# One score mask term instead of three, a reordered opening, and expert tiles that start from five routed rounds

**Trace summary.** One profiled execution on the slowest core, in us unless ns is written; L12 is line 12 of the kernel. 1 busy time (PEld: TensorE's weight loads), 2 busy tenths in 40 slices (PEclk: granted clock), 3 DMA queues, 4 the chain that ended last, 5 costly groups with the idle time before them and its releaser, 6 DMA issues.

```text
span 381.6 us, 11565 instructions
## 1 busy us (share of the span) xinstructions
PE 311.9 (82%) x3720; PEld 253.8 (67%) x3720; DVE 254.1 (67%) x755; ACT 232.9 (61%) x566; POOL 234.2 (61%) x385
## 2 busy tenths in 40 slices
PE   1739689798989979797987089899999999998940
PEld 0215366575657656575765089889999999998930
DVE  5736379878888888798868736685545555556652
ACT  1332378578788888887887046556666666666520
POOL 6644155533586887857567786577877665666550
PEclk9955589999999999999999579999999999999995
DMA  7669873546573553522021486565976767669846
GB/s 181 119 190 167 247 183 102 153 64 182 145 197 107 153 168 108 161 80 75 19 77 37 111 244 206 173 209 164 272 235 197 242 196 215 205 167 354 266 119 192
DMA packets 62282, 63.74 MB, mean 167 GB/s; under 512 B 14157, under 2 KB 46308, under 8 KB 62064
## 3 DMA queue, kind: packets, MB, share of 16 engines
q1 hardware_dynamic: 55168, 50.59, 49.1%
q0 software_dynamic: 4320, 8.47, 6.4%
q10 hardware_dynamic: 2736, 3.94, 3.3%
HBM read 37.65 MB, written 11.88 MB: 130 GB/s over the span
## 4 chain that ended last, share of the span: by engine, by line
PE 41%; POOL 22%; issue 15%; DVE 8%; SPq 6%; DMA 4%; ACT 2%; DVEq 1%; POOLq 0%; ACTq 0%
PE sexp L1254 16%; PE smax L1245 14%; POOL dispatch_d L708 12%; SPq L450 5%; DVE shift L1325 3%; PE smax L1050 2%; PE tail L1094 2%; POOL rstd L668 2%; DMA mask_cols<-mask_t_dram 1%; DMA stacks<-result_d 1%; POOL qpart L625 1%; POOL shift L632 1%; POOL xq L620 1%; DVE stats L1297 1%; ACT probs L992 1%
## 5 line engine op out<-in xcount | busy, mean ns | idle before, releaser
L1325 DVE TENSOR_REDUCE shift<-smax 128x4 f32<-128x512 f32 x128 | 87.0, 684 | 37.1 <-PE smax L1050 36.1
L794 POOL DMA_INDIRECT result_d<-y_out,stacks x71 | 70.7, 996 | 31.0 <-issue 29.2
L708 POOL DMA_INDIRECT dispatch_d<-rows_out,row_i x64 | 63.7, 996 | 34.1 <-DVE rows_out L1454 16.8
L879 ACT ACTIVATE probs<-sexp 128x512 f32<-128x512 f32 x128 | 74.2, 592 | 12.7 <-PE sexp L1058 11.7
L1254 PE MATMUL sexp<-w_sb,probs 128*128 x568 | 76.3, 277 | 3.9 <-ACT probs L992 3.7
L1245 PE MATMUL smax<-probs,w_ring 128*128 128x128 f32 x568 | 77.7, 281 | 1.9 <-ACT probs L988 1.0
L1784 DVE TENSOR_TENSOR probs<-smax,b_cols 128x512 f32<-128x512 f32 x71 | 49.1, 691 | 41.9 <-PE smax L1245 39.2
L1254 PEld LDWEIGHTS sexp<-w_sb,probs 128*128 128x128 f32 x568 | 69.1, 192 | 6.5 <-issue 6.5
L1245 PEld LDWEIGHTS smax<-probs,w_ring 128*128 128x128 f32 x568 | 70.7, 196 | 3.3 <-issue 2.8
L992 ACT ACTIVATE probs<-probs 128x512 f32<-128x512 f32 x71 | 44.8, 631 | 38.4 <-DVE probs L1784 37.7
L1050 PE MATMUL smax<-stacks 64*128 64x128 bf16 x512 | 49.5, 231 | 10.2 <-DMA stacks<-shift_t 3.1
(11 more groups left out here) (213 smaller groups left out, 503.4 us busy)
## 6 DMA issues: line engine op xcount, KB each, us to landing
w_ring<-w_t_dram SPq DMA_DIRECT2D x71, 256.0 KB, 3.6
stacks<-kpart SPq DMA_DIRECT2D x48, 128.0 KB
stacks<-qpart SPq DMA_DIRECT2D x48, 128.0 KB
stacks<-dispatch_d SPq DMA_DIRECT2D x71, 65.0 KB, 3.2
stacks<-result_d ACTq DMA_DIRECT2D x12, 256.0 KB, 4.6
w_sb<-w_t_dram SPq DMA_DIRECT2D x8, 256.0 KB
out_dram<-xw SPq DMA_DIRECT2D x8, 256.0 KB, 3.3
ctx<-ctx_t_dram SPq DMA_DIRECT2D x7, 256.0 KB, 3.0
```

Of the source, the lines that this page charges most:

```text
L708: nc.gpsimd.indirect_dma_start(out=dispatch_d, out_offset=bass.IndirectOffsetOnAxis(ap=row_i[r % RR][:, k, b:b + 1], axis=0), in_=rows_out ...
L794: nc.gpsimd.indirect_dma_start(out=result_d, out_offset=bass.IndirectOffsetOnAxis(ap=xg[r][:, D + 1:D + 2].bitcast(U32), axis=0), in_=y_ou ...
L879: nc.scalar.activation(dst, sexp[hp][:], ACT.Exp).then_inc(exp_done, 1)
L1325: nc.vector.tensor_reduce(shift4[n % 2][:, hp, 0, 4 * m:4 * m + 4], smax[hp][:], AX.X, ALU.max, negate=True).then_inc(max_taken, 1)
```

**Starting point.**

| what | value |
|---|---|
| time, median of 3 runs | 382.61 us (380.68 to 383.52) |
| the profiled execution's own time | 383.36 us |
| its span | 381.6 us |
| granted TensorE clock, mean | 0.924 |
| busy: PE, DVE, POOL, ACT | 82%, 67%, 61%, 61% |
| chain that ended last, by engine | PE 41%, POOL 22%, issue 15%, DVE 8%, SP queue 6% |
| POOL stores of routed rows (`dispatch_d`) | 64, 996 ns each, 12% of the chain |
| POOL sends of tile results (`result_d`) | 71, 996 ns each, 70.7 us |

**Task.**

```python
B, S, D, H, E, K, FF = 32, 128, 128, 16, 8, 2, 512
def xattn(xq, ctx, mask):                 # head size 8
    q = heads(xq @ Wq.T); k, v = heads(ctx @ Wkv.T)
    s = q @ k.T / sqrt(8)
    s = where(mask[:, :, None] & mask[:, None, :], s, -1e9)
    return merge(softmax(s) @ v) @ Wc.T
def moe(x):                               # 4096 tokens
    top, idx = top_k(x @ router.T, 2)     # 2 of 8 experts
    p = softmax(top)
    return sum_e w_e(p, idx) * (gelu(x @ w1[e].T + b1[e]) @ w2[e].T + b2[e])
x = x + xattn(layernorm(x), ctx_1024, mask)
x = x + moe(layernorm(x))
```

**Change tried.** The mask of the scores had three bf16 terms, with the key side multiplied by the mask beforehand. It becomes one term: a fill of -(2^60) on the key side where a key is masked, in one slot of each half, beside ones and zeros that POOL writes once into the three stacks; the products of the context with the mask and their broadcast loads are gone. In the opening, the loads are spaced by a wait on the first x and spread over the SP and ACT queues, with four of the twelve part loads of group 0 issued from ACT; k of group 0 is projected first; VectorE scales the first x and takes the lowest q part; the projection of q of group 1 moves into slot 0, and the turn of x moves to a later place within its slot. The other loads of x are spread over slots 1 to 5. The first tiles come from five rounds (32 tiles) instead of six (40), and their table is worked out in slots 28 to 31. Tile 0 is turned, and its first product made, in the last slot; the loads of tiles 1 to 5 wait one for another. What VectorE did of the last round ahead of the tiles, and the stores of round 6 on POOL, go between the tiles; the second table starts two tiles later and in smaller steps.

```diff
--- before.py
+++ after.py
...
-SENDS = {1: 1, 2: 2, 3: 3, 4: 2}
-SENDS_LAST = {0: 3, 1: 3, 2: 2}
+SENDS = {2: 2, 3: 2, 4: 2, 5: 2}
...
-FIRST_ROUNDS = 6
-FIRST_BATCHES = FIRST_ROUNDS * GB
-FIRST = FIRST_BATCHES * SEQ * TOPK // P - EXPERTS
+FIRST_ROUNDS = 5
+OLD_ROUNDS = 6
+OLD_BATCHES = OLD_ROUNDS * GB
...
-PADS_AT = 24
-LAST_SENDS_AT = 8
+PADS_AT = 16
+SENDS_BEFORE = 2
+LAST_SENDS_AT = 9
+TABLE_AT = 8
...
-            def load_x(part):
-                at = slice(*LN_PARTS[part])
-                sp.dma_start(xs[:, at, :], x[:, at, :]).then_inc(x_loaded[part], 16)
-
-            def load_kmask(g):
-                to, of = (kmask8[g], mask) if g < 2 else (kmask[g % RING], mask_d)
-                sp.dma_start(to[:], of[g:g + 1, :].to_broadcast([P, GT])).then_inc(ctx_loaded[g % RING], 16)
+            def load_x(g):
+                at = slice(GB * g, GB * (g + 1))
+                sp.dma_start(xs[:, at, :], x[:, at, :]).then_inc(x_loaded[g], 16)
 
             def load_ctx(g):
                 sp.dma_start(ctx_sb[g % RING][:], ctx_t[:, g * GT:(g + 1) * GT]).then_inc(ctx_loaded[g % RING], 16)
-                load_kmask(g)
 
             def load_terms(g):
                 if g >= RING:
                     sp.wait_ge(sexp_done, UNITS * GB * (g - RING + 1))
+                if 0 < g < RING:
+                    sp.wait_ge(cleared, CLEARS[g])
                 if g:
                     sp.wait_ge(terms_loaded, 32 * g)
-                for tile, terms in ((kstack[g % RING], key_terms_d), (qstack[g % RING], query_terms_d)):
-                    src = terms[g].rearrange("h s t -> (h s) t").rearrange("s (o t) -> s o t", o=1)
-                    sp.dma_start(tile[SIDE::SLOTS], src.to_broadcast([2 * SLOTS, PAIRS, GT])).then_inc(terms_loaded, 16)
+                for tile, terms in ((kstack[g % RING], mask_fill_d), (qstack[g % RING], mask_rows_d)):
+                    src = terms[g:g + 1, :].rearrange("a (o t) -> a o t", o=1)
+                    sp.dma_start(tile[SIDE + SLOTS::HALF], src.to_broadcast([2, PAIRS, GT])).then_inc(terms_loaded, 16)
...
             load_x(0)
-            load_kmask(0)
+            sp.dma_start(mask_cols8[:], mask_t).then_inc(mask_cols_loaded, 16)
             sp.dma_start(mask_rows8[:], mask).then_inc(masks_loaded, 16)
+            sp.wait_ge(x_loaded[0], 16)
             load_x(1)
             load_ctx(1)
+            sp.wait_ge(mask_prep, MASK_STEPS)
+            sp.dma_start(mask_fill_d, mask_fill[:]).then_inc(terms_stored, 16)
+            sp.dma_start(mask_rows_d, mask_rows[:]).then_inc(terms_stored, 16)
+            sp.wait_ge(cleared, CLEARS[0])
+            load_part(0, 0, "k")
             load_x(2)
-            sp.wait_ge(mask_prep, MASK_STEPS)
-            for h in range(2):
-                sp.dma_start(key_terms_d[:, h], key_terms).then_inc(terms_stored, 16)
-                sp.dma_start(query_terms_d[:, h], query_terms).then_inc(terms_stored, 16)
-            for part in range(3):
-                load_part(0, part, "k")
-            sp.wait_ge(terms_stored, 64)
+            load_part(0, 2, "k")
+            sp.wait_ge(terms_stored, 32)
             load_terms(0)
-            for part in range(3):
-                load_part(0, part, "q")
-            sp.dma_start(mask_d, mask_rows[:]).then_inc(mask_stored, 16)
+            load_part(0, 0, "q")
+            load_part(0, 2, "q")
+            sp.dma_start(wc_sb, wc_t).then_inc(out_weights_loaded, 16)
+            sp.dma_start(router_sb[:], router_t).then_inc(router_loaded, 16)
+            sp.wait_ge(cleared, CLEARS[1])
+            load_part(1, 0, "k")
             load_terms(1)
-            sp.wait_ge(mask_stored, 16)
+            load_part(1, 1, "k")
+            load_part(1, 2, "k")
             load_ctx(2)
...
-                if s in (1, 2):
+                if 1 <= s <= 5:
                     load_x(s + 2)
...
+                if 0 < t < WRING:
+                    sp.wait_ge(xg_loaded[t - 1], 16)
...
-            def mask_ctx(g):
-                ctx_ready(pool, g)
-                pool.wait_ge(k_done, g - 1)
-                pool.wait_ge(ctx_masked, g)
-                nc.gpsimd.tensor_tensor(ctx_m[g % 2][:], ctx_sb[g % RING][:], kmask[g % RING][:], ALU.mult).then_inc(ctx_masked, 1)
+            def set_keys(i):
+
+                pool.wait_ge(one_col_set, 1)
+                nc.gpsimd.tensor_copy(stacks[:, 2 * i * SW:(2 * i + 1) * SW], one_col[:].to_broadcast([P, SW])).then_inc(cleared, 1)
+
+            def clear_queries(i):
+                nc.gpsimd.memset(stacks[:, (2 * i + 1) * SW:(2 * i + 2) * SW].bitcast(U32), 0).then_inc(cleared, 1)
 
...
+            set_keys(0)
+            clear_queries(0)
             query_scale(0)
-            scale_rows(0)
+            set_keys(1)
+            split_low(0, krest, kpart, k_split)
+            clear_queries(1)
             query_scale(1)
-            split_low(0, krest, kpart, k_split)
             scale_rows(1)
...
-            for _ in range(TOPK * GB):
-                send_next(FIRST_ROUNDS)
+            for _ in range(SENDS[5]):
+                send_next(OLD_ROUNDS - 1)
+            for _ in range(SENDS_BEFORE):
+                send_next(ROUND - 2)
             row_scale(ROUND - 1)
             place_rows(ROUND - 1)
-            scale_gap(ROUND - 1)
-            share_ratio(ROUND - 1)
 
             def between(t):
 
-                n, off = divmod(t - LAST_SENDS_AT, 3)
+                if t < TOPK * GB - SENDS_BEFORE:
+                    send_next(ROUND - 2)
+                if t == 3:
+                    scale_gap(ROUND - 1)
+                    share_ratio(ROUND - 1)
+                n, off = divmod(t - LAST_SENDS_AT, 2)
                 if off == 0 and 0 <= n < TOPK * GB:
                     send_next(ROUND - 1)
...
+            def copy_xg(t, i):
+                act.wait_ge(xg_turned, t + 1)
+                nc.scalar.activation(xg_t[i], xg_ps[i] if t else first_xg_ps, ACT.Copy).then_inc(xg_copied, 1)
+
+            def first_gelu():
+
+                act.wait_ge(pow_set, 3)
+                nc.scalar.activation(gelu_taker[:], zero[:], ACT.Gelu)
...
+            def load_part(side, part):
+
+                if side == "k":
+                    act.wait_ge(k_split, 3)
+                    tile, parts, src, landed = kstack[0], K_PARTS, kpart[part], k_loaded
+                else:
+                    act.wait_ge(q_split, (1, 3, 4)[part])
+                    tile, parts, src, landed = qstack[0], Q_PARTS, qpart[part], q_loaded
+                for slot in range(len(parts)):
+                    if parts[slot] == part:
+                        act.dma_start(tile[slot::SLOTS], src[:]).then_inc(landed, 16)
...
             def project_k(g, bank):
-                pe.wait_ge(ctx_masked, g + 1)
-                nc.tensor.matmul(bank[:], wkv_sb[:, 0:D], ctx_m[g % 2][:], start=True, stop=True).then_inc(k_done, 1)
+                ctx_ready(pe, g)
+                nc.tensor.matmul(bank[:], wkv_sb[:, 0:D], ctx_sb[g % RING][:], start=True, stop=True).then_inc(k_done, 1)
...
+            def turn_first():
+                pe.wait_ge(xg_loaded[0], ring_count(0, 0))
+                pe.wait_ge(max_taken, UNITS * BATCH)
+                nc.tensor.transpose(first_xg_ps, xg[0][:, 0:D], ident[:]).then_inc(xg_turned, 1)
...
+                if s == LAST_SLOT:
+                    turn_first()
+                    pe.wait_ge(table_steps, FIRST_STEPS)
+                    experts = table_values(mybir.EngineType.PE, expert_of, 0, EXPERTS - 1)
+                    up(0, 0)
...
             def between(t):
 
-                if t == 1:
+                if t == 4:
                     rank(ROUND - 1)
-                if t == 4:
+                if t == TABLE_AT - 1:
                     pe.wait_ge(carried, ROUND)
                     routed(pe, ROUND - 1, RANKS_STEP)
+                    nc.tensor.matmul(old_total_ps, ones_b[:], carry[:, OLD_ROUNDS, :], start=True, stop=True)
                     nc.tensor.matmul(total_ps, ones_b[:], carry[:, ROUND, :], start=True, stop=True).then_inc(total_done, 1)
 
-            pe.wait_ge(resid_done, BATCH)
-            pe.wait_ge(table_steps, FIRST_STEPS)
-            pe.wait_ge(w2_loaded, 16 * EXPERTS)
-            turn_tile(0, 0, 0, True)
-            experts = table_values(mybir.EngineType.PE, expert_of, 0, EXPERTS - 1)
             for t in range(TILES):
-                up(t, t % 2)
+                if t:
+                    up(t, t % 2)
                 if t + 1 < TILES:
...
-            def mask_first_ctx(g):
-                ctx_ready(dve, g)
-                if g:
-                    dve.wait_ge(ctx_masked, g)
-                nc.vector.tensor_tensor(ctx_m[g][:], ctx_sb[g][:], kmask8[g][:], ALU.mult).then_inc(ctx_masked, 1)
-
-            dve.wait_ge(mask_cols_loaded, 16)
-            step(nc.vector.tensor_scalar(mask_cols[:], mask_cols8[:], float(HD) ** -0.5, None, ALU.mult))
+            def first_rows():
+
```

(176 more changed lines are left out.)

222 lines of the change are left out of this document (99 added, 123 removed).

**Forecast.** The opening was taken as bound by small steps and the SP queue, slots near TensorE and VectorE limits, tiles by TensorE, with a 9.07 us idle between. 382.6 - 18 + 3 = 367.6, stated as 367 us, range 359 to 374.

**Outcome.** New time over old: 0.9578, so faster.

The changed kernel takes 365.5 us, median of 10 runs (362.65 to 368.76), beside 381.22 us of the kernel before (379.3 to 385.77). The ratio, which is worked out from the fast runs alone and so is not exactly the quotient of the two medians, is 0.9578, with a 95% interval of 0.9535 to 0.9621: 4.2% faster. The profiled spans are 366.1 and 381.6 us, 15.5 us apart.

What follows compares the result with a forecast made beforehand.

Steps and rivals of the forecast that it cites:

- the sum of the prediction: Whole kernel: 382.6 us, less 18 for opening and change-over in series, plus 3 charged, gives 367.6, stated as 367 us.
- the opening: Start of the kernel, bound by small steps and the SP queue: 5 us off the first scores, 7 by the fourth slot.
- the slots: Attention slots: called near the limits of TensorE and VectorE, with no gain counted in the sum.
- the change-over: Between slots and tiles: the 9 us wait for the sixth round's rows goes, with some 2 us of slow clock.
- The charge against it: Between the tiles: VectorE's last-round work and fourteen POOL stores of 1.27 us, with tile 32 waiting for them; 3 us charged.
- The strongest way to the other side: POOL falls behind, tile 32 waits 12 us or more, opening gains only 2 us: about 384 us; no separate chance given.

**Why the sum of the prediction held and two of its terms did not.**

**The measured time.** The prediction said 367 us, 359 to 374, and the change takes 365.5 us. The sum came out by luck: the prediction took 5.7 us too much for the opening (7 against 1.3) and charged 3.1 too little for the tiles (3 against 6.1), and it left out 8.7 us that the slots gained. Only the change-over had the size it said, 11 us.

**The main cause.** Two kinds of waits of TensorE went away. At the change-over from attention to the expert tiles, TensorE had idled 9.07 us until POOL's stores of the sixth routed round had landed and could be read back; with the first tiles taken from five rounds their rows are there early. When the loads were made to wait for the sixth round again, the kernel took 376.2 us in place of 367.5, 8.8 us more, and an idle stretch of 8.06 us came back. In the attention slots, TensorE had waited 1.27 us in every fourth slot of the middle part until VectorE had read q out of a bank that the ranks of a round overwrite, and 0.7 us until it could turn x. The change moved VectorE's reading of q to an earlier slot and the turn of x to a later place in its slot; with these two moves taken back the kernel took 375.05 us, ratio 0.9797 in place of 0.9578, about 8 us more, and the slots 147.3 us in place of 140.2. With both kinds of waits brought back, and tile 0 done after the last slot, nothing of the gain was left: 384.5 us, ratio 1.0118.

**The change-over was right in its cause and its total.** The prediction counted 9 us of wait and 2 us of slow clock, 11 together. From batch 30 to the first gelu it is 16.6 us before and 5.3 after, 11.3 less; up to the seventh gelu only 8.2 of them are left. The wait for the sixth round, put back alone, cost 8.8 us in the times and 9.6 in the spans, the slow first products with it; so wait and slow clock together are nearer 9 us than the 11 of the prediction. In the kernel before the granted clock was 0.50 from 215 to 220 us, behind an idle TensorE, and 0.51 from 220 to 225. The Trainium skill, in "TensorE: Matmul & The Clock Gate", "What's actually happening", says that the gate follows how busy the engine has been; the rows of the kernel before agree, since 1.2 GHz comes behind the idle stretch. In the changed kernel the slow clock did not go altogether: it was 0.50 from 199 to 202 us too, behind waits of at most 1.05 us, and 1.00 again from 203 us on. A kernel that differs from it only in where POOL's last stores stand, 30 us further on, had 1.00 throughout there, so this stretch differs from execution to execution and no run explains it. Doing tile 0 inside the last slot, which was part of the change, did little: with tile 0 done after the last slot the kernel took 367.5 us, ratio 0.9631 (0.9559 to 0.9703).

**The opening was wrong.** The prediction took 5 us at the first scores and 7 us by the fourth slot, and put the 7 into the sum. The first scores came 4.7 us earlier, which was right, and the fourth slot 4.0 us earlier. But the first x with attention added came only 1.3 us earlier, at 57.1 us, and with the two moves in the slots taken back it came at 58.9, later than the 58.4 of the kernel before; the kernel before with only the two moves, so with the old opening, had it at 56.4. So even the 1.3 us are the moves', and the new opening by itself gave nothing at this mark. The failed step is that a head start at the first scores is kept: in the slots behind it VectorE was full and the clock low. An operation of VectorE on four elements took 1.83 us there, for as long as POOL cleared a tile (1.80 us, same start), where the same operation takes 0.16 us while POOL is idle; TensorE then idled 1.57 us for the reduction behind it. From 45 to 50 us VectorE was busy 4.93 of 5 us, mostly with reductions of the scores, and between them with four statistics of x, 0.28 us each, that the change had put in these slots. The Trainium skill, in "SBUF — State Buffer", section "SBUF: two separate sides", describes a port pair that VectorE in some of its modes and GpSimd take as an exclusive lock, so that the loser is blocked for the whole instruction; the equal lengths here agree with that, and no run took the block away. How the 2.7 us lost between the fourth slot and the first output divide between this block, the moved statistics and the lower clock from 50 to 55 us (0.50 against 0.92) was not taken apart and stays open.

**The slots were left out.** The prediction called them near the limits of TensorE and VectorE and gave them no term. They became 8.7 us shorter, 148.9 to 140.2. The failed step is to read a high busy share as a limit: before, TensorE was busy 35.6 of 40 us (110 to 150 us), and of the missing 4.4 us 3.9 were waits with a name, at two places that the change moved. The moves alone, in the kernel before, gave 375.85 us, ratio 0.9847 (0.9776 to 0.9917), and 5.1 us in the slots; the rest needs something that the change did to POOL as well, because there TensorE's next wait is for POOL's split of the row maxima, 2.4 us in 42 us. In that trace the split stands behind three stores of routed rows in a row, 1.3 us each, where the changed kernel has two ahead of it; the product of the context with the mask, 1.17 us, is followed by 2.20 us of idle POOL. That speaks for the new spread of the stores and against the mask products, but no run tested them apart.

**The charge against it was right in kind and too small.** The prediction named POOL's stores of the last rounds between the tiles, and tile 32 waiting for them, and charged 3 us. The tiles took 6.1 us back up to the last gelu: 4.2 us at tile 32 (2.62 us of idle TensorE and a slow start behind it) and 3.2 us in the first seven tiles, less some gains elsewhere. With the stores of the last round packed into successive tiles the 4.2 us went away in the trace (5.9 us from tile 30 to 33 in place of 10.1); the timed ratio, 0.9562 (0.9498 to 0.9627), is 0.0016 below the change's, 0.6 us, so that the times do not show the 4.2 us. Of the 3.2 us 2.6 have a name: waits of TensorE for loads (1.36 and 1.21 us at tiles 4 and 5) that SP issues one behind the other, 3.5 to 3.7 us apart. VectorE's routing of the last round between the tiles may hold the rest; no run took one of them away.

**What did not come.** The strongest way to the other side, tile 32 waiting 12 us or more and an opening that gains only 2 us, was half right: the opening did gain under 2 us, but tile 32 cost 4.2.

**The rest of the change.** With the two moves taken back, tile 0 done after the last slot, and the loads of tiles waiting for the sixth round, what is left of the change took 384.5 us beside 380.0, ratio 1.0118 (1.0056 to 1.0181). The new opening and the single mask term did not pay for themselves on their own. What the change did to POOL pays where the moves have made POOL's wait the next one: with the moves the rest of the change takes four slots from 20.85 to 19.54 us, and without them only from 21.28 to 20.83.

**What to carry to other kernels.**

An engine that is 90% busy in a stretch still has something to give if its idle tenth has a name: list the waits of one period and ask which neighbouring instruction in the queue could stand in their place. A lead at the first instruction of a pipeline is not a gain until it shows at the first output; compare the traces at several marks. When a stage is started earlier by giving it fewer inputs, the wait moves to the first item that needs the remaining ones, so price that item as well.

**What the runs showed of the hardware.**

- Some operations of VectorE last until a POOL instruction that runs beside them ends, however small they are: 1.83 us for 128x4 elements beside a 1.80 us clearing by POOL, and 1.56 us for the same operation beside another one, where it took 0.16 us while POOL was idle (at 54.46 us in the kernel before). It depends on the operation: one with two inputs ran beside a third clearing in 0.17 us. The second and the third case:

```profile
13.14 1.80 POOL L594 MEMSET stacks<- 128x2048 uint32 x1
...
13.41 1.56 DVE L1334 TENSOR_SCALAR moment_sum<-moment_sum 128x4 f32<-128x4 f32 x1
...
17.59 1.80 POOL L631 MEMSET values<- 128x2048 f32 x1
...
19.02 0.17 DVE L1329 TENSOR_TENSOR mean_diff<-stats 128x4 f32<-128x4 f32 x1
```

- In the opening the scaling of x (two inputs, 128x512) took 2.34 us beside a 1.89 us copy by POOL and ended 0.55 us after it, where VectorE's next operation of that shape took 0.68:

```profile
8.27 1.89 POOL L591 COPY stacks<-one_col 128x2048 f32<-128x2048 f32 x1
...
8.37 2.34 DVE L1492 TENSOR_TENSOR xq<-xw,qscale 128x512 f32<-128x512 f32 x1 [0.89 <-POOL qscale L604]
...
10.63 0.68 DVE L1342 TENSOR_TENSOR krest<-feed,kpart 128x512 f32<-128x512 f32 x1
```

- The granted clock differs between executions of the same instructions. Three kernels with the same opening and the same slots (the changed one, the one with tile 0 after the last slot, and the one that waits for the sixth round) had 0.85, 0.75 and 0.50 from 35 to 40 us; their first x with attention added came at 57.1, 56.4 and 56.7 us, within 0.7 us of each other.
